# Both attentions of a two-layer kernel: the value product with the exponentials as the stationary operand

## What was changed

The product with the values is turned around. The exponentials of 128 queries are the stationary operand, and the values of a head with a column of ones behind them (65 columns, stored 66 apart) move; so a full tile has 8 matmuls of 65 columns, and the sums come out as column 64, with queries on partitions. VectorE inverts 8 sums a partition and writes the scaled result to one of two buffers, TensorE turns it with four transposes into the bank of the output projection (a new unit, 17), and VectorE copies it to where the two-step eviction put it before. The two PSUM banks of the output become one tensor `pav`. The projection units are spread singly over the tiles instead of in batches. The value evictions write with the stride of 66.

```diff
         nc.sbuf_tensor("idx", [128, 224], U32) as idx,
         nc.psum_tensor("pst0", [128, 1024], F32) as pst0,
         nc.psum_tensor("pst1", [128, 1024], F32) as pst1,
-        nc.psum_tensor("pb4", [128, 512], F32) as pb4,
-        nc.psum_tensor("pb5", [128, 512], F32) as pb5,
+        nc.psum_tensor("pav", [128, 1024], F32) as pav,
         nc.psum_tensor("pb6", [128, 512], F32) as pb6,
         nc.psum_tensor("pb7", [128, 512], F32) as pb7,
         nc.Block() as block,
     ):
         pst = [pst0, pst1]
+        pb4, pb5 = pav[:, 0:512], pav[:, 512:1024]
         pb = [pst0[:, 0:512], pst0[:, 512:1024], pst1[:, 0:512], pst1[:, 512:1024],
               pb4[:, :], pb5[:, :], pb6[:, :], pb7[:, :]]
...
@@ -220,9 +220,10 @@
                 self.xdst = x_res if L == 0 else out_t
                 if L == 0:
 
-                    self.vtm, self.kfm = 8192, 40960
+                    self.kfm = 40960
                     self.wqb = [57344, 45056]
-                    self.qt, self.ones, self.cs = 47104, 47616, 47744
+                    self.vt = [8192 + 264 * kc for kc in range(15)] + [46080]
+                    self.qt, self.cs = 47104, 47744
                     self.wv_sb, self.q = 51840, [53888, 54400, 54912]
                     self.pt = [2 * TC * i for i in range(4)]
                     self.oall = [12288, 12288 + NHC * TC]
...
@@ -271,16 +269,19 @@
 
                 n = self.nkc[qi // 8]
                 if n == 4:
-                    batch = {1: (0, 4), 3: (4, 8)}
+                    at = {1: (0, 1, 2), 2: (3, 4, 5), 3: (6, 7, 17)}
                 elif n == 8:
-                    batch = {1: (0, 4), 3: (4, 8), 5: (9, 13), 7: (13, 17)}
+                    at = {1: (0, 1, 2), 2: (3, 4), 3: (5, 17), 4: (6, 7), 5: (9, 10, 11), 6: (12, 13, 14), 7: (15, 16)}
                 elif n == 12:
-                    batch = {1: (0, 4), 4: (4, 8), 7: (9, 13), 10: (13, 17)}
+                    at = {1: (0, 1, 2), 2: (3, 4), 3: (5,), 4: (17,), 5: (6, 7), 6: (9,), 7: (10, 11), 8: (12,),
+                          9: (13,), 10: (14, 15), 11: (16,)}
                 elif self.L:
-                    batch = {1: (0, 4), 5: (4, 8), 9: (9, 13), 13: (13, 17)}
+                    at = {1: (0, 1, 2), 2: (3,), 3: (4,), 4: (17,), 5: (5,), 6: (6,), 7: (7,), 8: (9,), 9: (10,),
+                          10: (11,), 11: (12,), 12: (13,), 13: (14,), 14: (15,), 15: (16,)}
                 else:
-                    batch = {1: (0, 4), 4: (4, 8), 9: (8, 13), 13: (13, 17)}
-                return batch.get(kc, (0, 0))
+                    at = {1: (0, 1, 2), 2: (3,), 3: (4,), 4: (17,), 5: (5,), 6: (6,), 7: (7,), 8: (9,), 9: (8,),
+                          10: (10,), 11: (11,), 12: (12,), 13: (13,), 14: (14,), 15: (15, 16)}
+                return at.get(kc, ())
 
             def heads(self, p):
                 if self.L == 0:
...
@@ -792,6 +793,8 @@
 
         def t_late(t, ic):
 
+            if ic == 0:
+                t_oturn(t, atts[0], 31)
             if 1 <= ic < 9:
                 grp = 23 + ic
...
@@ -922,9 +925,12 @@
             elif u == 8:
                 if qi + 2 < 32:
                     t_qrot(t, a, qi + 2)
+            elif u == 17:
+                if qi:
+                    t_oturn(t, a, qi - 1)
             elif qi >= 8:
-                if u == 9 and qi >= 9:
-                    t.wait_ge(c_fuse[a.L], qi - 8)
+                if u == 9:
+                    t.wait_ge(c_nrm[a.L], qi)
                 t_out_mm(t, a, qi - 8, u - 9, pb7[:, :])
                 if a.L == 0 and u == 16 and qi >= 11 and qi % 2:
                     t_turn1(t, (qi - 11) // 2)
@@ -945,29 +951,45 @@
                          start=True, stop=True)
             m.then_inc(c_s[L], 1)
 
+        def t_oturn(t, a, qi):
+
+            L = a.L
+            t.wait_ge(c_o[L], qi + 1)
+            if qi >= 8:
+                t.wait_ge(c_fuse[L], 24 if qi == 31 else qi - 7)
+            for b in range(4):
+                i = t.transpose(xlq[:, b * 128:b * 128 + 128], a.on[qi % 2][:, b * 128:b * 128 + 128],
+                                cst16[:, B_ID:B_ID + 128])
+            i.then_inc(c_ot[L], 1)
+
+        def t_oturn_last(t, a):
+
+            t.wait_ge(c_o[1], 32)
+            for b in range(4):
+                i = t.transpose(xlp[:, b * 128:b * 128 + 128], a.on[1][:, b * 128:b * 128 + 128],
+                                cst16[:, B_ID:B_ID + 128])
+            i.then_inc(c_ot[1], 1)
+
         def t_av(t, a, i):
 
             L = a.L
             qi, kc = a.tile[i]
             n = a.nkc[qi // 8]
-            f = a.first(qi, kc)
-            st, sp = kc == 0, kc == n - 1
             pt = a.pt[i % 4]
-            pa, pc = a16t[:, pt + f:pt + TC], a16t[:, pt + TC + f:pt + 2 * TC]
-            v0 = a.vtm + kc * a.vwid + a.heads(qi % 8)[1] * HD
-            one = a16t[:, a.ones:a.ones + 64]
             if L and kc >= 4 * (qi // 8):
                 t.wait_ge(c_msk, 4 * qi + kc - 4 * (qi // 8) + 1)
             else:
                 t.wait_ge(c_exp[L], i + 1)
             if kc == 0 and qi:
-                t.wait_ge(c_ox[L], qi)
-            t.matmul(pb4[0:64, f:TC], a16t[:, v0:v0 + 64], pa, start=st, stop=sp)
-            t.matmul(pb4[64:128, f:TC], a16t[:, v0 + 64:v0 + 128], pc, start=st, stop=sp)
-            if kc == 0 and qi:
-                t.wait_ge(c_oy[L], qi)
-            t.matmul(pb5[0:64, f:TC], one, pa, start=st, stop=sp)
-            t.matmul(pb5[64:128, f:TC], one, pc, start=st, stop=sp).then_inc(c_av[L], 1)
+                t.wait_ge(c_o[L], qi)
+            for b in range(a.first(qi, kc) // 128, 4):
+                for h in range(2):
+                    p0, v0 = pt + h * TC + b * 128, a.vt[kc] + a.heads(qi % 8)[1 + h] * 66
+                    o0 = (2 * b + h) * 128
+                    m = t.matmul(pav[:, o0:o0 + 65], a16t[:, p0:p0 + 128], a16t[:, v0:v0 + 65],
+                                 start=(kc == 0 and b % 2 == 0 and h == 0), stop=(kc == n - 1),
+                                 skip_group_check=True)
+            m.then_inc(c_av[L], 1)
 
         def t_att(t, a):
             L = a.L
...
@@ -993,8 +1015,7 @@
                 if i + 2 < ntile:
                     t.wait_ge(c_exp[L], i + 1)
                     t_scores(t, a, i + 2)
-                u0, u1 = a.units(qi, kc)
-                for u in range(u0, u1):
+                for u in a.units(qi, kc):
                     t_unit(t, a, qi, u)
                 if i:
                     t_av(t, a, i - 1)
@@ -1002,6 +1023,8 @@
             if L == 0:
                 return
             for grp in range(24, 28):
+                if grp == 26:
+                    t_oturn_last(t, a)
                 for p2 in range(7):
                     t_out_mm(t, a, grp, p2, pb[ob[grp - 24]])
             t.wait_ge(c_nrm[L], 32)
...
@@ -1388,6 +1411,8 @@
 
         def v_late(v, ic):
 
+            if ic == 0:
+                v_nrm(v, atts[0], 31)
             if ic in (4, 6, 8, 10, 12):
                 v_turned1(v, (ic + 18) // 2)
...
@@ -1426,6 +1451,12 @@
             L = a.L
             if L == 0:
                 v.wait_ge(c_tab[L], 16)
+            rows = 15 if L == 0 else 16
+            i = v.memset(a16t[:, a.vt[0]:a.vt[0] + rows * a.nvh * 66]
+                         .rearrange("p (g w) -> p g w", w=66)[:, :, 64:65], 1.0)
+            if L == 0:
+                i = v.memset(a16t[:, a.vt[15]:a.vt[15] + 264].rearrange("p (g w) -> p g w", w=66)[:, :, 64:65], 1.0)
+            i.then_inc(c_ms[L], 1)
             for c in range(a.nkv):
                 for tc in range(NTC):
...
@@ -1446,14 +1477,14 @@
                 for hf in range(a.nhalf):
                     n = tt * a.nhalf + hf
                     v.wait_ge(c_vmm[L], n + 1)
-                    d0 = a.vtm + tt * a.vwid + hf * 512
-                    src = pb[6 + n % 2][:, 0:a.wvw]
+                    d0, nh = a.vt[tt] + hf * 528, a.wvw // 64
+                    dst = a16t[:, d0:d0 + nh * 66].rearrange("p (g w) -> p g w", w=66)[:, :, 0:64]
+                    src = pb[6 + n % 2][:, 0:a.wvw].rearrange("p (g w) -> p g w", w=64)
                     if L == 1:
-                        v.tensor_tensor(a16t[:, d0:d0 + a.wvw], src,
-                                        a16t[:, a.bvb + hf * 512:a.bvb + hf * 512 + a.wvw],
-                                        ALU.add).then_inc(c_vev[1], 1)
+                        bv = a16t[:, a.bvb + hf * 512:a.bvb + hf * 512 + a.wvw].rearrange("p (g w) -> p g w", w=64)
+                        v.tensor_tensor(dst, src, bv, ALU.add).then_inc(c_vev[1], 1)
                     else:
-                        v.tensor_copy(a16t[:, d0:d0 + a.wvw], src).then_inc(c_vev[0], 1)
+                        v.tensor_copy(dst, src).then_inc(c_vev[0], 1)
 
         def v_q(v, a, qi):
 
...
@@ -1478,23 +1509,25 @@
         def v_oev(v, a, qi):
 
             L = a.L
+            v.wait_ge(c_av[L], a.base[qi + 1])
+            if qi >= 2:
```

(42 more changed lines are left out.)

## The computation

```python
# layer 0: 16 query heads, 4 key/value heads of 64, rotary embedding, no mask
scores = jnp.einsum('bhqd,bhkd->bhqk', Q, K) / jnp.sqrt(jnp.float32(HD))
attn = jax.nn.softmax(scores, axis=-1)
out = jnp.einsum('bhqk,bhkd->bhqd', attn, V)
out = out.transpose(0, 2, 1, 3).reshape(B, N, D)
return out @ Wo
# layer 1: 16 heads of 64 each, causal mask
scores = jnp.einsum('bqhi,bkhi->bhqk', Q, K) / jnp.sqrt(jnp.float32(HEAD_SIZE))
mask = jnp.triu(jnp.full((S, S), -10000.0, dtype=scores.dtype), k=1)
probs = jax.nn.softmax(scores + mask, axis=-1)
vals = jnp.einsum('bkhi,bhqk->bqhi', V, probs)
return vals.reshape(B, S, NUM_HEADS * HEAD_SIZE) @ W_out + b_out
```

## Baseline

| | before |
|---|---|
| time, median of 3 runs (us) | 2447.07 (2445.88 to 2455.18) |
| the profiled execution, its slowest core: span (us) | 2464.7 |
| TensorE busy, share of the span | 94% |
| VectorE busy | 42% |
| ScalarE busy | 44% |
| GpSimd busy | 21% |
| mean granted TensorE clock, cores 0 to 3 / 4 to 7 | 0.984 / 0.988 |
| 850 to 950 us (layer 0's attention): TensorE / ScalarE busy (us), exponentials | 99.35 / 90.56, 98 |
| 950 to 1050 us | 99.66 / 84.42, 91 |
| 2100 to 2200 us (layer 1's attention) | 96.26 / 62.85, 76 |
| 2300 to 2400 us | 96.75 / 79.37, 91 |
| exponentials, first and last start (us) | 837.1 and 2437.4 |
| VectorE reciprocal 128x512: count, mean (ns) | 64, 3353 |

### One profiled run, no edit

How to read it: one execution, slowest core, us unless ns; L and a number is a source line. 1 busy time by engine, 2 the same in 40 slices (tenths; PEclk the granted TensorE clock), 3 DMA queues, 4 the chain that set the end, 5 groups by cost and what they waited for, 6 DMA issues and landing times.

```text
span 2464.7 us, 39691 instructions; the slowest of 8 cores (2418.7 to 2464.7 us)
## 1 busy us (share of the span) xinstructions
PE 2314.3 (94%) x13254; PEld 942.5 (38%) x13254; DVE 1045.6 (42%) x1532; ACT 1095.8 (44%) x1411; POOL 520.6 (21%) x700
## 2 busy tenths in 40 slices
PE   6979999999868899999999999999999998999997
PEld 3434544454333222223333344444444443332222
DVE  6663333333341245565565543201220246766455
ACT  5423333333201498888888811111111003567774
POOL 4334444454315100000000011100110002211101
PEclk9989999999989899999999999999999999999999
DMA  8036676554615300111112033301220121121211
GB/s 269 14 122 233 199 243 188 189 192 135 205 45 159 107 18 18 31 48 52 31 48 65 18 112 121 136 9 43 86 69 1 47 86 31 57 69 61 77 44 52
DMA packets 80911, 229.93 MB, mean 93 GB/s; under 512 B 27152, under 2 KB 27184, under 8 KB 75728
## 3 DMA queue, kind: packets, MB, share of 16 engines
q0 software_dynamic: 51056, 152.08, 19.8%
q1 hardware_dynamic: 29664, 75.31, 8.9%
HBM read 377.75 MB, written 41.68 MB: 170 GB/s over the span
## 4 chain that ended last, share of the span: by engine, by line
PE 83%; DVE 6%; DMA 3%; issue 3%; ACT 2%; DVEq 2%; another core or an unknown queue 1%; POOL 0%; ACTq 0%; SPq 0%; POOLq 0%
PE pb L965 10%; PE pst L942 10%; PE pb L842 7%; PE pb L969 6%; PE pst L820 6%; PE pst L824 6%; PE pst L701 5%; PE pb L736 5%; PE pst L711 5%; PE pb L894 5%; PE pb L914 4%; PE pb L880 3%; PE pst L864 3%; ACT a16t L1128 2%; DMA a16t<-l_wgu,idx 1%
## 5 line engine op out<-in xcount | busy, mean ns | idle before, releaser
L1128 ACT ACTIVATE a16t<-pst 128x1024 bf16<-128x1024 f32 (+1 forms) x832 | 750.5, 979 | 206.1 <-PE pst L944 201.9
L965 PE MATMUL pb<-a16t 128*64 128x512 bf16 (+1 forms) x832 | 326.0, 392 | 1.8 <-DVE a16t L1486 1.8
L966 PE MATMUL pb<-a16t 128*64 128x512 bf16 (+1 forms) x832 | 326.1, 392 | 0.0
L942 PE MATMUL pst<-a16t 64*128 64x512 bf16 (+1 forms) x832 | 310.7, 374 | 13.9 <-ACT a16t L1128 13.3
L944 PE MATMUL pst<-a16t 64*128 64x512 bf16 (+1 forms) x832 | 312.6, 376 | 0.0
L970 PE MATMUL pb<-a16t 128*64 128x512 bf16 (+1 forms) x832 | 307.2, 369 | 0.0
L969 PE MATMUL pb<-a16t 128*64 128x512 bf16 (+1 forms) x832 | 306.0, 368 | 0.8 <-DVE a32t L1487 0.8
L1493 DVE RECIPROCAL a32t<-a32t 128x512 f32<-128x512 f32 x64 | 214.6, 3353 | 5.8
L1410 DVE TENSOR_TENSOR a16t<-a32t,pst 128x512 bf16<-128x512 f32 x96 | 65.9, 688 | 336.1 <-PE pst L824 336.0
L942 PEld LDWEIGHTS pst<-a16t 64*128 64x128 bf16 x832 | 76.8, 92 | 331.8 <-issue 330.3
L1107 ACT ACTIVATE a32t<-pst 128x512 f32<-128x512 f32 x96 | 57.3, 597 | 289.9 <-PE pst L820 289.9
(11 more groups left out here) (183 smaller groups left out, 3439.0 us busy)
## 6 DMA issues: line engine op xcount, KB each, us to landing
y_d<-g_sb SPq DMA_DIRECT2D x79, 256.0 KB
a16t<-l_wq POOLq DMA_DIRECT2D x64, 256.0 KB, 3.0
a16t<-l_g POOLq DMA_DIRECT2D x48, 256.0 KB, 3.2
a16t<-l_u POOLq DMA_DIRECT2D x48, 256.0 KB, 3.3
a32t<-x_in SPq DMA_DIRECT2D x22, 512.0 KB, 4.6
x_res<-a32t SPq DMA_DIRECT2D x16, 512.0 KB, 2.9
a16t<-l_d SPq DMA_DIRECT2D x24, 256.0 KB, 2.9
a32t<-x_res SPq DMA_DIRECT2D x12, 512.0 KB, 4.5
```

Of the source, the lines that this page charges most:

```text
L942: t.matmul(ps[:, f:512], a16t[0:64, k0:k0 + 128], a16t[0:64, q0 + f:q0 + TC], start=True, stop=True)
L965: t.matmul(pb4[0:64, f:TC], a16t[:, v0:v0 + 64], pa, start=st, stop=sp)
L966: t.matmul(pb4[64:128, f:TC], a16t[:, v0 + 64:v0 + 128], pc, start=st, stop=sp)
L1128: s.activation(a16t[:, pt:pt + 2 * TC].rearrange("p (h w) -> p h w", w=TC)[:, :, f:TC], pst[i % 2][:, 0:1024].rearrange("p (h w) -> p h w" ...
```

## Measured

Change in run time: -5.5%.

| | before | after |
|---|---|---|
| time, median of 4 runs (us) | 2447.85 (2445.88 to 2455.18) | 2310.95 (2308.06 to 2331.22) |
| ratio, 95% interval | | 0.9452 (0.9407 to 0.9496) |
| span of the profiled core (us) | 2464.7 | 2306.5 |
| TensorE / VectorE / ScalarE busy | 94% / 42% / 44% | 93% / 34% / 47% |
| first attention (us) | 579.7 | 501.1 |

The account below looks back on a forecast made before the run. TensorE was taken to bound both attentions, with ScalarE close behind as next limit. Savings of 70 us in the first and 45 us in the second sum to 115 us, giving 2332 us, range 2295 to 2390.

Parts of the forecast that it names:

- The forecast had 0.37: TensorE, both attentions: eight 65-column value matmuls with fresh weights take 0.28 us, 0.37 with one change of tiling, against 0.56 before.
- some hundredths: TensorE tiles where projections needed their own tiling change before the value matmuls: some hundredths of a us saved besides 0.19.
- the forecast took 0.09: TensorE's timeline in the first attention: each change of the array's tiling costs about 0.09 us, 0.32 against 0.24 a step.
- evenly matched near 0.94 us: First attention: TensorE would need about 0.94 us a tile, as much as ScalarE, so both will not be full.
- 0.98 to 1.00 us a tile and 70 us less: First attention, 512 tiles: 0.98 to 1.00 us a tile, saving 0.14 of 1.13 us each, 70 us.
- the step that failed: Second attention, 320 tiles: 192 save 0.17 us and 128 diagonal ones 0.10, less some eviction waits, 45 us.
- off the path: VectorE: the removed long reciprocals are not on the path; removing them only keeps the new eviction short.
- The new costs: Both attentions: four transposes per group of heads give back about 0.02 us a tile; second attention, some waits on output evictions.
- The forecast slower end: Value matmuls: fresh weights from the exponentials cost 75 ns, not 35; kernel ends near 2510 us; chance of slower 0.04.

## Looking back

### Why the kernel became 137 us faster, and what the prediction had of it

The forecast was 2332 us (2295 to 2390); the kernel took 2310.95, 21 us less.

**The main cause is the short moving side of the value product.** Before, values and row sums of a tile were four matmuls of 512 columns, two at a time on halves of the array, and with the change of tiling behind them they took 0.56 us of TensorE, which was busy for 99.79 us of 100. After, eight matmuls of 65 columns with the exponentials as weights take 0.35 us with that change. The forecast had 0.37, from thirteen 79-column matmuls elsewhere in the kernel before that started 35 ns apart; here they start 32 ns apart. With 128 moving columns and all else as in the changed kernel, they took 0.54 us, the first attention took 580.4 us, as before (579.7), instead of 501.1, and the second was 43.4 us longer than in the changed kernel. So with 128 columns 122.7 of the 140 us that the attentions lost are gone again. The Trainium skill's page "TensorE: Matmul & The Clock Gate", section "Weight-path perf modes — Fast Weight Load (FWL) and DoubleRow", says that loads of a full 128 columns of weights that are not fp32 get a fast path, measured there at about twice the normal speed. That such loads come cheap agrees with this trace, where only 32 ns pass from one matmul to the next, load included; how much faster than a normal load it is, no run here shows. The profile lists a single load with 98 ns, which is its length and not its price.

**Spreading the projections is worth having only with the turned product.** The forecast priced it with "some hundredths" of a microsecond a tile for changes saved and did not ask what either half does alone. With only the spreading the attentions took 46.2 us longer than before: a unit between scores and value matmuls that use half of the array's columns has a change of tiling on each side, and 0.32 us passed from the unit to the value matmuls instead of 0.22 to 0.24. With only the turned product they were 77.0 us shorter, and spreading on top of it brought the other 63.0 us. In the turned kernel the units have the same tiling as the value matmuls, so a unit alone costs no change, and both engines need close to the same time a tile in the first attention (0.92 us of ScalarE, about 0.95 of TensorE), so that a batch of about 1.1 us starves ScalarE (breaks of 0.6 us) and in the tiles after it TensorE waits (50.7 us of waits for ScalarE from 850 to 1300 us, 9.7 with the units spread). In the second attention this gain lies in the blocks with long steps (22 us); in the two with steps of 4 and 8 tiles spreading cost 4.6 us. That a change of the array's tiling mode drains the engine is what the Trainium skill's page "TensorEngine Tiling (Array Packing)" says under "Key Properties"; in this trace a change takes 0.08 to 0.10 us, by 0.32 us between starts instead of 0.22 to 0.24 (the forecast took 0.09).

**First attention: right, a little small.** The forecast took TensorE and ScalarE as evenly matched near 0.94 us, and had 0.98 to 1.00 us a tile and 70 us less. It measured 501.1 us over 512 tiles, 0.98 each, and 78.6 us: the saving a tile was 0.15, not 0.14 us. The reason given holds as well: ScalarE takes 0.92 us an exponential, and TensorE alone would need about 0.95 us a tile (an estimate, from 0.98 less its 9.7 us of waits for exponentials and 5.3 for the eviction in 450 us); the 0.03 us above that are those waits.

**Second attention: the step that failed.** The forecast was 45 us and the stage lost 61.3. The wrong sentence is that the long reciprocals of VectorE (128x512, 3.35 us, once for each group of heads) lie off the path. In the first block of the second attention a step of four tiles is 6.4 us, VectorE's work nearly fills it (3.35 us of reciprocal and four others of 0.7 us each), and the take-out of the query projection came behind the reciprocal; TensorE waited for the bank, 1.83 us in the step shown. With the reciprocal of the kernel before cut to 128x8 (and the normalization multiplying by the sums, which takes the same time), the second attention became 16.8 us shorter and the first did not move (0.7 us). Its first block fell from 48.8 to 38.8 us by this alone, and the changed kernel takes 39.0, so there the turned product and the spreading together brought nothing more. Another 3 us went from the second block (1.7 on three other cores) and 3.4 us from the end of the kernel, where the last reciprocal stood ahead of the last output projections. VectorE's 42% of the span hid this, an average over stages; 9.5 us of TensorE waiting for that take-out, in six waits, stood in the trace of that block before the change. The 16.8 us are about as much as the forecast was short by in this stage. No run put the long reciprocal back into the changed kernel, so that the two gains add up is not shown directly. Two sums speak for it: the 43.4 us that 128 moving columns cost in this stage and the 16.8 us make 60.2 of the 61.3; and the changed kernel with 128 columns, which has the short reciprocal, takes 392.4 us for the stage, where the kernel before with the short reciprocal takes 393.4.

**The new costs were as small as forecast.** The four transposes a step take about 0.24 us of TensorE between a scores pair and the value matmuls, and the single output buffer makes TensorE wait for the eviction 5.3 us in 450 us of the first attention.

**The forecast slower end did not come.** It wanted 75 ns for a matmul with fresh weights from the exponentials. They cost 32 ns, and the granted clock was 1.00 (the 2.4 GHz level) in a 100 us stretch of each attention, in both kernels.

### What to carry to other kernels

- When a product has a small side (64 values and one sum here) and a side that changes anyway, price both ways round: few long matmuls on a part of the array, or many short ones with fresh weights. Here 65 columns won by 0.21 us a tile, and with 128 columns the first attention took as long as before (580.4 and 579.7 us).
- Whether to spread or to batch small work depends on what its neighbours in the instruction stream look like: against another tiling of the array each separate piece pays for a change; with the same tiling no change is paid, and spreading keeps the second engine fed. The same schedule cost 46 us in one kernel and gained 63 us in the other, and even there the two blocks of the second attention with short steps lost 4.6 us.
- Before calling a long instruction of a lightly loaded engine harmless, look at the shortest stage that contains it. 42% over the kernel was nearly all of a 6.4 us step in one block.

### What the hardware showed that was not expected

A matmul with fresh 128x128 weights costs little less for 16 columns than for 65. In the kernel after, eight of 16 columns (ahead of the routing) come between eight of 128 and one of 512:

```profile
55.42 0.61 PE L602 MATMUL pav<-cst,a16t 128*128 128x128 bf16 x8
55.86 0.35 PE L612 MATMUL pb<-cst,xn_sb 128*128 128x16 bf16 x8
56.07 1.89 PE L629 MATMUL pst<-xn_sb,a16t 128*128 128x512 bf16 x8
```

From their first start to the next group's 0.21 us pass, 26 ns each. Those of 65 columns are 32 ns apart, those of 79 were 35, and those of 128 take 55 ((55.86 - 55.42) / 8, and 56 for the value matmuls with 128 columns: (0.54 - 0.09) / 8, with the change of tiling taken off). So a quarter of the columns saves only 6 of 32 ns, and in these rows the price does not go by the moving columns between 16 and 65. By this estimate a narrower value head would have made a value matmul cheaper by a fifth at most.
